# Sums by source: a stream of constant products in front of each window, and the subtraction of block bases moved

## The diff under test

TensorE multiplies a constant bf16 identity with 512 constant bf16 columns into a bank that the stage doesn't use otherwise, 64 times in front of the stage's first window and ten times in front of each other window. VectorE subtracts the bases of a window at the end of the window two before it, in the group's first addition, instead of in the first group of the window before it; in the first window, the bases of the second are subtracted in the second group.

```diff
+            def stream(n):
+                for _ in range(n):
+                    nc.tensor.matmul(pb[1][:, :], ident_h[:, :], h3[:, :, :].rearrange("p b f -> p (b f)")[:, 0:512], start=True, stop=True)
+
             def sum_records(i, first, last):
                 for w in range(SW):
                     at = window_of(pe, e0[0], (i * SW + w) * W, W - 1)
+                    stream(STREAM_FIRST if first and w == 0 else STREAM_WINDOW)
                     for r in range(R):
...
                         later = (r + AHEAD) % R
-                        rows_ = src_rows(*window) if window and later == 0 else None
+                        rows_ = None
+                        if first and w == 0 and r == R - AHEAD:
+                            rows_ = src_rows(0, 1)
+                        elif r == R - 1 and (w + 2 < SW or not last):
+                            rows_ = src_rows(i + (w + 2) // SW, (w + 2) % SW)
                         for u in range(U):
...
                             added = schain.link(add_step(acc, at[r * U:(r + 1) * U], s_bank[r], ACC, u))
+                            if u == 0 and rows_ is not None:
+                                schain.wait(rows_)
+                                dve.sem_inc(src_rows_ready, 1)
                             if window and u in DVE_HOT:
-                                if u == 0 and rows_ is not None:
-                                    schain.wait(rows_)
-                                    dve.sem_inc(src_rows_ready, 1)
                                 src_row_one_hot(*window, later, u)
...
+STREAM_FIRST, STREAM_WINDOW = 64, 10
```

## The program it belongs to

```python
h = jnp.maximum(_layernorm(x), 0.0)
flow = mlp(concat([h[future], h[past], edge_attr]))    # forward and backward, 400,000 rows of 64
flow_total = segment_sum(flow, concat([dst, src]), 12500)
x = x + mlp(flow_total)
h = jnp.maximum(_layernorm(x), 0.0)
x = x + segment_sum(h[src_or_dst_rows], other_rows, 12500)
```

## Baseline

| | |
|---|---|
| time, median of 3 runs | 7241.18 us (7226.58 to 7250.68) |
| profiled execution: its time / its span | 7240.35 us / 7238.7 us |
| TensorE busy, whole span | 4434.2 us (61%) |
| VectorE busy | 3196.5 us (44%) |
| GpSimd busy | 5196.1 us (72%) |
| ScalarE busy | 1351.8 us (19%) |
| mean granted TensorE clock, whole span | 0.621 |
| sums by source, first one-hot product to last | about 4335 to 5120 us |
| TensorE in that stage: idle ahead of the products of line 1010 (one of the two groups of tiles) | 60.2 us, of it 59.8 us for GpSimd's one-hot matrices |

### Profiler output for the unedited kernel

The page is one execution under the profiler, slowest core; times in us unless marked ns, Lnnn a source line. Parts: engine busy times, 40 slices in busy tenths (PEclk is TensorE's granted clock), DMA queues, the critical chain, the costliest instruction groups (busy, mean ns, idle before and its releaser), DMA issues.

```text
span 7238.7 us, 126960 instructions
## 1 busy us (share of the span) xinstructions
PE 4434.2 (61%) x23195; PEld 4001.4 (55%) x23196; DVE 3196.5 (44%) x15358; ACT 1351.8 (19%) x4288; POOL 5196.1 (72%) x5767
## 2 busy tenths in 40 slices
PE   4666666666666666666666679999733333333333
PEld 3555555555555555555555569999533333333333
DVE  5444444444444444444444466666523232323232
ACT  2222222222222222222222234444100000000000
POOL 2777777777777777777777766666277777777776
PEclk8766667766677666676666685555555555555555
DMA  5222222222222222222222223333111111111111
GB/s 154 44 46 43 43 43 43 43 43 43 42 43 42 43 42 42 43 42 42 42 42 42 41 35 73 73 73 71 25 14 14 14 14 14 14 14 14 14 14 20
DMA packets 1109392, 290.44 MB, mean 40 GB/s; under 512 B 992782, under 2 KB 1058701, under 8 KB 1108518
## 3 DMA queue, kind: packets, MB, share of 16 engines
q0 software_dynamic: 153824, 183.68, 10.7%
q1 hardware_dynamic: 954758, 88.54, 10.3%
q10 hardware_dynamic: 576, 16.16, 0.7%
HBM read 223.49 MB, written 82.32 MB: 42 GB/s over the span
## 4 chain that ended last, share of the span: by engine, by line
POOL 59%; issue 27%; DVE 5%; PE 4%; DVEq 2%; DMA 2%; POOLq 0%; ACT 0%; ACTq 0%; SPq 0%
POOL records L620 21%; POOL ring L674 20%; POOL ring L610 18%; DVE acc L1259 3%; DVEq L331 1%; PE bank L1010 1%; DVE oht L1330 1%; DVE ohd L1330 1%; DMA ring<-records 1%; DVEq L1259 1%; PE bank L943 0%; PE bank L1035 0%; PE bank L846 0%; PE bank L944 0%; DMA row_next<-in_sd 0%
## 5 line engine op out<-in xcount | busy, mean ns | idle before, releaser
L620 POOL DMA_INDIRECT records<-rec,pos x1664 | 1648.5, 991 | 528.1 <-issue 509.7
L674 POOL DMA_INDIRECT ring<-h_rows,didx x1568 | 1490.4, 951 | 594.9 <-issue 477.5
L610 POOL DMA_INDIRECT ring<-t_rows,sidx x1568 | 1520.2, 970 | 485.2 <-issue 481.8
L943 PE MATMUL bank<-ring,ident 128*128 x3328 | 1096.5, 432 | 1253.6 <-DMA ring<-t_rows,sidx 1249.0
L943 PEld LDWEIGHTS bank<-ring,ident 128*128 128x128 f32 x3328 | 870.1, 320 | 1309.1 <-issue 1309.0
L1065 PE MATMUL bank<-ring,ohd 128*128 x1664 | 376.2, 402 | 1281.7 <-POOLq L684 1281.1
L1065 PEld LDWEIGHTS bank<-ring,ohd 128*128 128x128 f32 x1664 | 362.8, 330 | 1294.9 <-issue 1294.9
L1268 DVE TENSOR_TENSOR prod<-bank,q_row 128x392 f32<-128x392 f32 x416 | 235.5, 566 | 1896.7 <-PE bank L959 1896.6
L944 PE MATMUL bank<-w,cmb 113*128 113x128 f32 x3328 | 1027.8, 411 | 0.0
L1259 DVE TENSOR_TENSOR acc<-acc,bank 128x65 f32 x3328 | 731.6, 220 | 525.2 <-issue 275.9
L1259 DVE TENSOR_TENSOR xs<-xs,bank 128x32 f32 x1664 | 303.2, 182 | 1390.5 <-PE bank L1065 1377.5
(11 more groups left out here) (211 smaller groups left out, 6525.0 us busy)
## 6 DMA issues: line engine op xcount, KB each, us to landing
ring<-records SPq DMA_DIRECT2D x104, 536.0 KB, 4.2
rec_i<-by_d_sd SPq DMA_DIRECT2D x1664, 1.0 KB
cmb<-by_d_ea SPq DMA_DIRECT2D x1664, 8.0 KB
records<-rec,pos POOLq DMA_INDIRECT x1664
ring<-t_rows,sidx POOLq DMA_INDIRECT x1568
ring<-h_rows,didx POOLq DMA_INDIRECT x1568, 2.4
by_d_ea<-in_ea ACTq DMA_DIRECT2D x8, 1579.0 KB, 18.9
t_rows<-cmb SPq DMA_DIRECT2D x26, 256.0 KB, 2.2
```

The costliest lines, as they stand in the source:

```text
L610: nc.gpsimd.indirect_dma_start(out=ring[:, m * W + r * U + u, :], out_offset=None, in_=t2_rows, in_offset=bass.IndirectOffsetOnAxis(ap=sid ...
L620: nc.gpsimd.indirect_dma_start(out=records, out_offset=bass.IndirectOffsetOnAxis(ap=pos[:, r, u:u + 1].bitcast(U32), axis=0), in_=rec[:, r ...
L674: nc.gpsimd.indirect_dma_start(out=h2g[:, w * W + t, :], out_offset=None, in_=h2_rows, in_offset=bass.IndirectOffsetOnAxis(ap=didx[:, k, t ...
L943: nc.tensor.matmul(p, ident[:, :], ring[:, bass.ds(at[u], 1), :].rearrange("p a c -> p (a c)"), start=True, stop=False)
```

## Timing with the edit

The kernel now needs 1.3% more time.

The kernel takes 7332.13 us (median of 6 runs, 7327.49 to 7338.77), against 7239.59 us before in the same comparison: a ratio of 1.013, 95% interval 1.0116 to 1.0144. It is slower by 92 us, outside the stated range.

What follows compares the result with a forecast made beforehand. The prediction took TensorE at half clock to be the busiest engine, with VectorE nearly as slow and setting the pace after the change. From 7241 us it subtracted 16 us, giving 7225 us, range 7204 to 7290.

Steps and rivals of the forecast that it cites:

- The prediction's only gain, 16 us: At the end of each four windows, VectorE's wait for TensorE shrinks: at most 0.94 us, 26 times, 24 us, counted as 16.
- The moved subtraction was taken as free: In the sums by source, subtracting earlier ends most of TensorE's 59.8 us wait for GpSimd's one-hot columns; no cost was counted.
- a window's products take about 2.2 us at the full clock: Ten added products of 512 columns per window take TensorE 2.2 us at clock 1.00 and 4.4 us at 0.50.
- The 64 products in front: Added products before the stage's first window take about 14 us, inside the 19.2 us for which TensorE is idle there.
- I expect the stream to hold it up for most of the window: In the sums by source, the added products keep TensorE's clock at 1.00 for most of each window.
- 5.9 us of TensorE's work against VectorE's 7.41: Per window TensorE needs 5.9 us if the clock stays up, 11.7 if down; VectorE's windows follow after 7.41 us.
- 32 passes in a row took 4.0 us and not 3.7: A window's 32 TensorE passes, 7.3 us before the change, would take 3.7 us at the full clock.
- The prediction's own way to the slower side: Clock falls back between streams, mean 0.70: TensorE needs 8.4 us a window, 104 windows end at about 7315 us; slower: 0.26.
- the step is 0.8 and not 0.7 us: At mean clock 0.70, TensorE's 8.4 us per window was put at 0.7 us more than now.

## Review

### Why the prediction was wrong

**The main cause.** The kernel went from 7239.59 to 7332.13 us. VectorE set the pace of the sums by source before the change, not TensorE, so a faster TensorE had next to nothing to win; and the ten products form one block in front of each window (sixteen tiles in four groups), which in about half of the windows ran at half clock, took 4.0 to 4.4 us and kept VectorE without results. VectorE's idle time ahead of a window's first addition rose from 1.37 to 2.00 us on average, 65 of the stage's 82 us (20 more are VectorE's own work taking longer); its additions were really waiting for TensorE (they start within 0.2 us of its passes) in 49 of 104 windows, against one before.

The runs bear this out. With the products alone, and the subtraction left where it was, the kernel was slower by a ratio of 1.0055 (40 us) and the stage by 43 us (788.8 to 832.1), although TensorE's busy time in it fell by 18 us; VectorE's longer idle time there makes 44 us. With five products a window in place of ten the stage took 794.8 us, with none 788.3 us. With the subtraction moved and the same ten products spread as 3, 2, 3 and 2 over the window's groups the stage took 824.1 us, against 871.0 with the ten in one block. The clock alone does not order the times: with sixteen products a window it was 0.94 and the kernel was the slowest (7356.4 us); with only the 64 products in front of the stage it was 0.50 and the kernel as fast as before (ratio 0.9991).

**The gain was not there.** The prediction's only gain, 16 us, was a wait of VectorE for TensorE of 1.99 us at the end of each round of four windows. That was a misreading of the profile, which names TensorE there. Before the change the passes in question were done about 2.1 us before the addition at 4733.36, and with five products a window such a round's end took 8.34 us at clock 1.00, with the same 1.99 us of idle time, as it had at 0.50. The term measured 0. In the same way the first three windows of the stage took 21.58 us after the change at clock 1.00 and 21.64 us before at 0.50.

**The moved subtraction was taken as free; it was not.** The prediction said that it ends most of TensorE's 59.8 us of waiting for GpSimd. Of these, 19.2 us lie in front of the stage's first product, where the move can do nothing; the other 40.6 us did end. But GpSimd and TensorE were not the limit. With the subtraction moved and no products added the kernel was slower by a ratio of 1.004 (29 us), 15.5 us of it in the stage: a window of VectorE took 7.56 us (median) instead of 7.43. Where in VectorE's chain these 0.13 us arise was not isolated by a run.

**What was right.** TensorE ran at 1.2 GHz before; the products do raise the clock, to 0.82 on average over the stage; a window's products take about 2.2 us at the full clock (2.32 us from the first start to the last end) and about 4.4 us at half (4.00 to 4.43). The 64 products in front took 16.4 us, not 14, as their first part ran at half clock, and still fitted into TensorE's wait.

**The step that failed** on the way to the loss is "I expect the stream to hold it up for most of the window". The clock fell in about half of the windows: 48 of 102 began with a block at about half clock and took 8.88 us, the other 54 took 8.02 us, where 7.41 was expected for all. The prediction weighed 5.9 us of TensorE's work against VectorE's 7.41 and took the difference as harmless slack. The work was more: with sixteen products a window, 32 passes in a row took 4.0 us and not 3.7, and 0.60 us of loading registers, which the sum has at nothing, came on top, so ten products would make about 6.9 us at the full clock (an estimate from these rows). The rest was slack, which is idle time of TensorE, and the clock fell behind such gaps: after TensorE had stood nearly still from 4731.0 to 4731.9 us, the granted clock went from 1.00 to 0.50, and 47 of the 49 falls in the stage follow an idle time of 0.8 us or more. Then a slow block of over 4 us leaves VectorE idle for 2.9 us, VectorE is late with the matrices of the next window, TensorE waits for it, and the clock falls again. The prediction's own way to the slower side, with the clock back down between streams and windows of 8.4 us, comes nearest to what happened; it gave it 0.26 and 7315 us. The windows are in fact 8.375 us on average (871.0 / 104). That its 8.4 is so close is in part luck: counted from the 7.63 us of its own four windows the step is 0.8 and not 0.7 us, and it assumed a clock of 0.70 and a TensorE that is never idle, and what was measured is a clock of 0.82 with TensorE idle for 113 us of the stage (47 before).

The Trainium skill, "TensorE: Matmul & The Clock Gate", section "HAM oscillation — how this bites in real kernels", describes a loop in which bursts of products alternate with waits for DMA, and every burst starts at the slow clock. The trace agrees in that the block after the 0.88 us wait took 4.43 us, where one at full clock took 2.32 us. It differs in that the wait is for another engine and much shorter, and that the clock here fell just behind the wait, at 4732.0 to 4732.5, and not in it.

**The sizes do not add up quite.** The moved subtraction alone cost 29 us, the products alone 40 us, both together 92 us; in the stage the figures are 15.5, 43 and 82 us. In the traces, windows that begin with a block at the full clock take 8.02 us with both parts and 7.74 us with the products alone. VectorE's busy time in the stage is 20 us longer with both, 8 us with the subtraction moved alone and not longer with the products alone. Why the two add up to more than their sum stays open. Up to 11 us of the profiled difference lie outside the stage: the node network took 105.2 us before, from its first transposes to the first gather behind it, and 116.2 us after. Stretches in it (us, the engines' busy us and instructions, granted clock, DMA share, GB/s) before, and then after:

```profile
5140.00:5150.00 10.00, 9.63 (x50) 6.72 (x50) 5.41 (x17) 4.00 (x7) 0.00 (x0) 0.93 0.00 1
5150.00:5160.00 10.00, 7.98 (x43) 4.98 (x41) 6.22 (x19) 3.53 (x6) 0.00 (x0) 1.00 0.00 0
```

```profile
5225.00:5235.00 10.00, 10.00 (x31) 6.80 (x31) 3.83 (x13) 2.46 (x4) 0.00 (x0) 0.50 0.00 1
5235.00:5255.00 20.00, 20.00 (x61) 13.97 (x60) 8.29 (x26) 5.62 (x9) 0.00 (x0) 0.50 0.00 0
```

The same code ran there at the full clock for a while before, and at half after. It does not follow the change: with the subtraction moved alone, with sixteen and with five products the node network took 116 us, with the ten products alone 100.2 us, with the ten spread 105.0 us, and with only the 64 in front 94.7 us. The start of the stage moved as well, by up to 11 us. So differences between whole kernels of some 10 us say nothing of the change here, and the lengths of the stage are the better measure. What decides the clock in the node network stays open. So does whether some number of products holds the clock and keeps TensorE below VectorE's 7.4 us; but as VectorE set the pace already, that could at best cost nothing.

### What to carry to other kernels

Filler work that raises the clock can pay only where TensorE sets the pace. That it is the busiest engine does not show that: here it was 94% busy in the stage, and VectorE's windows of 7.4 and, at a round's end, 8.3 us were the whole time. Check it on the additions themselves: did each start right behind the product that it needs (0.15 us here), or a microsecond or two later (before the change, 103 of 104)? The engine that the profile names for a wait may have been done long before, and a wait that moves from one name to another, as from "issue" to TensorE here, is no new wait. A filler in front of the first product of a period sits in the same queue as the results that others wait for; and if the others then pace the loop, TensorE's idle time can bring the clock down again. Moving work to where it ends a wait is no gain if it lengthens the chain of the engine that is the limit.

### What the runs showed of the hardware

- Float32 passes of 65 columns with their weight loads kept TensorE 93% busy (187.04 of 200 us) and the clock stayed at 0.50 through the whole stage. When 64 products of 512 columns were put in front of them and none later, the clock was 1.00 at the first pass and back at 0.50 at 4343.0 us, less than 7 us behind that pass (4336.4 us), after TensorE had waited 1.03 us for a one-hot matrix.
- Sixteen passes in a row took 3.67 us at half and 1.90 us at full clock, the 32 of a window 7.3 and 4.0 us. With sixteen products a window, 0.60 us of each 8.08 us window had no instruction at all, where registers are loaded.
- In this stage a matrix of VectorE was followed 0.45 us later by the pass that waited for it (49 of 49 waits of 0.8 us or more after the change), and a pass 0.15 us later by the addition that waited for it.
- Even at a mean clock of 0.94 the loop with sixteen products (8.53 us a window, 887.6 / 104) was slower than the loop at 0.50 with none (7.58 us).
